# A second layout for the first input weights, and the first loads of x on another queue

### Which function is being tuned?

```python
h = gelu(einsum('bsh,bhi->bsi', x, Wi[e]) + bi[e], approximate=False)   # 512 -> 2048
o = einsum('bsi,bih->bsh', h, Wo[e]) + bo[e]                            # 2048 -> 512
r = o + x
mu = mean(r, -1);  var = mean((r - mu) ** 2, -1)
y = (r - mu) * rsqrt(var + 1e-12) * gamma[e] + beta[e]
y0, y1, y2, y3 = y.reshape(B, 512, 128, 4) along the last axis
out = [y0*ct + y1*st, -y0*st + y1*ct, y2*cp + y3*sp, -y2*sp + y3*cp]    # ct, st, cp, sp: cos and sin of theta[b], phi[b]
```

### Which lines change?

A new input, `first_weights`, holds the `Wi` columns of the first four tiles of every expert once more, laid out by expert, chunk, partition, tile and column. The four tiles' parts of a chunk are 2 KB in a row on each partition. The chunk loads of the first batch read from it; chunk 0 is still loaded in two parts, of one tile and of three. The loads of x chunks 2 and 3 move from SyncE's queue to ScalarE's, so that all four are issued there at the start. The order of the splits on ScalarE and VectorE changes too. The rest of the kernel is as before.

```diff
-def build(nc, xT, x_rows, experts, angles, weights, biases, params, out):
+def build(nc, xT, x_rows, experts, angles, weights, first_weights, biases, params, out):
...
                 tiles = slice(first, first + count)
-                sp.dma_start(w_raw[:, tiles, cols],
-                             weights[e_first, tiles][:, :, cols].rearrange("t p c -> p t c")) \
+                sp.dma_start(w_raw[:, tiles, cols], first_weights[e_first, k][:, tiles, :]) \
                     .then_inc(wi_landed[k] if landed is None else landed, 16)
-
-            def load_x(k):
-                sp.dma_start(x_raw[:, k, :], xT[0][:, k, :]).then_inc(x_landed[k], 16)
 
             load_chunk(0, 0, 1, first_landed)
             load_chunk(0, 1, RING - 1)
-            load_chunk(1)
-            load_x(2)
-            load_chunk(2)
-            load_x(3)
-            load_chunk(3)
+            for k in range(1, KC):
+                load_chunk(k)
             sp.dma_start(expert[:], experts).then_inc(expert_landed, 16)
...
-            for k in range(KC // 2):
+            for k in range(KC):
                 act.dma_start(x_raw[:, k, :], xT[0][:, k, :]).then_inc(x_landed[k], 16)
 
             act.wait_ge(constant_ready, 1)
             act.activation(table_loader[:], minus_half[:], ACT.Gelu)
-            high_x(0, range(1))
+            high_x(0, range(KC // 2))
             high_w_in(0, 0, 1, first_landed)
+            high_x(0, range(2, 3))
             high_w_in(0, 1, RING - 1)
-            for k in range(1, KC):
-                high_x(0, range(k, k + 1))
+            high_w_in(1)
+            high_x(0, range(3, KC))
+            for k in range(2, KC):
                 high_w_in(k)
...
             low_x(0, range(1))
             low_w_in(0, 1, 0, 1)
+            low_x(0, range(1, 2))
             low_w_in(0, 2, 1, RING - 1)
             for k in range(1, KC):
-                low_x(0, range(k, k + 1))
                 low_w_in(k, k + 2)
+                low_x(0, range(k + 1, min(k + 2, KC)))
...
+        "first_weights": Wi[:, :, :RING * P].reshape(E, KC, P, RING, P),
```

### Where does the old version spend its time?

How to read it: one execution, slowest core, us unless ns; L and a number is a source line. 1 busy time by engine, 2 the same in 40 slices (tenths; PEclk the granted TensorE clock), 3 DMA queues, 4 the chain that set the end, 5 groups by cost and what they waited for, 6 DMA issues and landing times.

```text
span 711.7 us, 9332 instructions
## 1 busy us (share of the span) xinstructions
PE 702.0 (99%) x3083; PEld 577.4 (81%) x3083; DVE 436.8 (61%) x591; ACT 327.7 (46%) x437; POOL 114.4 (16%) x150
## 2 busy tenths in 40 slices
PE   8999999999999999999999999999999999999996
PEld 5888888888888888888888888888888888887884
DVE  4544475556854578455775558754586555868657
ACT  5744453445444454444454444444444434543441
POOL 0220010003200041000410004100041000415002
PEclk9999999999999999999999999999999999999998
DMA  6724325353263433535244352543425343263301
GB/s 210 281 89 150 114 92 206 109 187 104 88 220 119 162 104 114 211 103 167 99 159 165 115 180 74 193 152 125 149 99 211 133 141 125 88 237 104 103 16 59
DMA packets 30592, 98.83 MB, mean 139 GB/s; under 512 B 3570, under 2 KB 5746, under 8 KB 29554
## 3 DMA queue, kind: packets, MB, share of 16 engines
q1 hardware_dynamic: 28050, 90.79, 37.3%
q0 software_dynamic: 2240, 7.34, 2.7%
q10 hardware_dynamic: 288, 0.52, 0.2%
HBM read 90.25 MB, written 8.39 MB: 139 GB/s over the span
## 4 chain that ended last, share of the span: by engine, by line
PE 93%; DVE 2%; ACT 1%; DMA 1%; issue 1%; SPq 1%; POOL 1%; DVEq 0%; POOLq 0%; ACTq 0%
PE h_bank L244 16%; PE h_bank L246 16%; PE h_bank L245 16%; PE row_bank L246 15%; PE row_bank L244 15%; PE row_bank L245 15%; DMA w_raw<-weights_dram 1%; DVE h_low L496 1%; ACT squares L472 0%; DVE result L534 0%; DVE rows L653 0%; POOL var_eps L746 0%; POOL rstd L749 0%; SPq L208 0%; DVEq L511 0%
## 5 line engine op out<-in xcount | busy, mean ns | idle before, releaser
L490 DVE TENSOR_TENSOR w_low<-w_raw,w_high 128x1024 fp32r<-128x1024 f32 x124 | 152.7, 1231 | 154.5 <-ACT w_high L374 154.5
L374 ACT CAST w_high<-w_raw 128x1024 fp32r<-128x1024 f32 x124 | 130.7, 1055 | 156.9 <-PE row_bank L246 156.7
L244 PE MATMUL row_bank<-w_high,h_high 128*128 128x512 f32 x512 | 199.2, 389 | 0.0
L245 PE MATMUL row_bank<-w_low,h_high 128*128 128x512 f32 x512 | 199.2, 389 | 0.0
L246 PE MATMUL row_bank<-w_high,h_low 128*128 128x512 f32 x512 | 199.2, 389 | 0.0
L244 PE MATMUL h_bank<-x_high,w_high 128*128 128x512 f32 x504 | 196.5, 390 | 1.0 <-DVE w_low L626 0.5
L246 PE MATMUL h_bank<-x_high,w_low 128*128 128x512 f32 x504 | 196.1, 389 | 0.0
L245 PE MATMUL h_bank<-x_low,w_high 128*128 128x512 f32 x504 | 196.1, 389 | 0.0
L380 ACT ACTIVATE hidden<-h_bank,bias 128x512 f32<-128x512 f32 x128 | 88.3, 690 | 196.3 <-PE h_bank L246 196.3
L496 DVE TENSOR_TENSOR h_low<-hidden,h_high 128x512 fp32r<-128x512 f32 x128 | 93.1, 727 | 103.4 <-ACT h_high L383 103.4
L244 PEld LDWEIGHTS h_bank<-x_high,w_high 128*128 128x128 f32 x504 | 94.7, 188 | 22.4 <-DVE w_low L490 1.3
(11 more groups left out here) (64 smaller groups left out, 262.3 us busy)
## 6 DMA issues: line engine op xcount, KB each, us to landing
w_raw<-weights_dram SPq DMA_DIRECT2D x124, 512.0 KB, 3.3
x_residual<-x_rows_dram SPq DMA_DIRECT2D x8, 1024.0 KB, 5.8
x_raw<-xT_dram SPq DMA_DIRECT2D x30, 256.0 KB, 5.0
out_dram<-result POOLq DMA_DIRECT2D x28, 256.0 KB, 2.4
param<-params_dram SPq DMA_DIRECT2D x8, 768.0 KB, 7.9
w_raw<-weights_dram SPq DMA_DIRECT2D x7, 256.0 KB, 5.5
out_dram<-result SPq DMA_DIRECT2D x4, 256.0 KB, 2.0
x_raw<-xT_dram ACTq DMA_DIRECT2D x2, 256.0 KB, 3.4
```

Of the source, the lines that this page charges most:

```text
L244: pe.matmul(bank, s_high, m_high, start=first, stop=False)
L245: pe.matmul(bank, s_high, m_low, start=False, stop=False)
L374: act.copy(w_high[:, slot if to is None else to, :], w_raw[:, slot, :]) \
L490: dve.tensor_tensor(w_low[:, to, :], w_raw[:, slot, :], as_f32(w_high[:, to, :]), ALU.subtract).then_inc(w_split, 1)
```

### How fast was the old version?

| | before |
|---|---|
| median of 3 runs | 715.42 us (713.49 to 716.12) |
| time of the profiled execution | 713.39 us |
| span of the profiled execution | 711.7 us |
| granted TensorE clock, mean | 0.997 |
| TensorE matmuls busy | 702.0 us, 99% of the span, 3083 matmuls |
| VectorE busy | 436.8 us, 61% |
| ScalarE busy | 327.7 us, 46% |
| 16 DMA engines busy, 4 to 8 us and 8 to 12 us | 0.71 and 0.92 |

### What happened to the run time?

New time over old: 1.0033, so close to no change.

The changed kernel took 715.92 us, the median of 12 executions (714.05 to 717.52). The kernel before, run beside it, took 713.46 us, the median of 12 (712.72 to 716.12). The ratio is 1.0033, with a 95% interval of 1.0023 to 1.0043: slower by about 2.4 us. The 715.42 us of the three times known ahead stood some 2 us too high; two of those three are the slowest of the twelve.

The account below looks back on a forecast made before the run. The prediction took the matmuls to bound the kernel, TensorE being busy for 99% of the span. Up to 1.4 us of waits gone, less 0.5 us for a later start, left 715.4 - 0.9 = 714.5 us, range 712.6 to 716.4 us.

Parts of the forecast that it names:

- -1.4 for the waits: First group's 48 matmuls: 12.5 us against 11.1 us without waits, so up to 1.4 us of TensorE idling goes.
- I take 0.5 us off for a later start.: Start of the kernel: two more x chunks ahead of or beside the first weights could land these later, costing 0.5 us.
- the rival: Start-up: first weights 2 us late behind 1 MB of x, TensorE idles, clock falls; about 718 us; slower by over 0.5%: 0.03.
- The change speeds that transfer: Last weight chunk's load, 5.87 us: x and first weights, 2.1 MB, there at about 9.5 instead of 12 us at 300 GB/s.
- The last chunk is ready at 10.8 us.: Last weight chunk of the first group: landed at about 9.5 us, both splits 1.3 us, so TensorE doesn't wait for it.
- TensorE is gapless behind the first group: After the first group TensorE waits for nothing worth naming, so the gain of about 0.9 us should last to the end.

### Why was the prediction wrong?

**What happened.** The kernel became 2.4 us slower, where a gain of 0.9 us was forecast. The main cause is that two more x chunks, 0.5 MB, were issued ahead of the first weights. These landed 4.79 instead of 2.7 us after their issue, TensorE idled 2.16 instead of 0.59 us before its first product, and its clock fell for some 3.4 us. Without the second layout, with the moved loads and the new order of the splits, the kernel took 715.70 us (ratio 1.0026, 1.0016 to 1.0035); with the moved loads and the layout, but the old order, 715.99 us (1.0031, 1.0011 to 1.0050); with the new layout alone 713.28 us (0.9995, 0.9986 to 1.0005). So the moved loads are what costs.

**The sum in rows.** With 20 matmuls on zeros in place of 11, the 48 products of the first group took 11.25 us, without wait or slow stretch. Before the change they took 12.53 us (5.86 to 18.39), so 1.28 us were lost to waits. After it they took 12.78 us (8.01 to 20.79), and the profile shows no long wait inside, so about 1.53 us are the slow clock. The slow products say the same: nine of them take 3.66 us (8.94 to 12.60), and the same nine take 2.16 us (9.19 to 11.35) in the run with 20 matmuls on zeros, 1.50 us less. The change is thus +2.15 us (later start) - 1.28 us (waits gone) + 1.53 us (clock) = 2.40 us, which is the difference of the spans, 714.1 - 711.7 us. The forecast had 0.5 for the start, -1.4 for the waits and nothing for the clock. Behind the first group both kernels take 693.3 us.

**"I take 0.5 us off for a later start."** This is the step that failed first: the start came 2.15 us later. The prediction saw the added x chunks "ahead of or beside" the first weights and priced them like a mild sharing of the engines. The trace shows that the queue with the older loads is served nearly alone: from 4 to 5 us ScalarE's queue, which carries x, moved 0.29 MB and SyncE's nothing, though SyncE had issued the first weights at 2.75 us. With x chunks 2 and 3 issued only at 4.01 us, behind the first weights, the first product was back at 5.71 us.

**No term for the clock.** This is the second step that failed: the sum put the clock at nothing, and it cost 1.5 us. Its fall stood only in the rival, which had the mechanism right: first weights 2 us late behind 1 MB of x, idling, a slower clock, 718 us, that is 2.6 us above the starting point. The loss was 2.4 us, and the chance given to it was a few per cent. A stretch of 3.43 us behind the long idle time was granted 0.52 of full speed, 1.2 instead of 2.4 GHz, and products lay 0.43 instead of 0.23 us apart. With 20 matmuls on zeros the idle time was 0.90 us, the grant stayed at 1.00, and the kernel took 714.67 us, with the weights just as late. The Trainium skill, "TensorE: Matmul & The Clock Gate", section "What's actually happening", says that the throttled clock is the default and that activity releases it. This trace agrees: 0.52 after 2.16 us of idling, 1.00 again after a stretch of steady products. How long the engine idles doesn't decide alone, though: with the later x loads only issued at 4.01 us it idled 2.37 us in the midst of steady products, and the grant stayed at 1.00. What decides isn't shown.

**"The change speeds that transfer", because rows of 2 KB replace rows of 512 bytes.** The layout did nothing of the kind. Both kernels move 5746 packets below 2 KB, which fits a destination that still holds 512 bytes in a row per tile; longer rows there weren't tried. Nor were such packets the limit. The forecast read 114 to 289 GB/s off the time of the 512-byte rows, but the same row of rates has 344 GB/s at 5.6 us, and the kernel before, from 5 to 6 us, moved 0.31 MB almost wholly in such packets:

```profile
DMA packets 609, 0.31 MB, mean 306 GB/s; under 512 B 20, under 2 KB 606, under 8 KB 609
```

From 7 to 8 us the changed kernel moved 0.34 MB in 683 of them. The rate did rise, from 225 to 282 GB/s between 2.4 and 9.6 us, but not by the layout: with that alone the same slices average 220 GB/s. With the layout and all of x issued at the start, it rose in every kernel profiled; why isn't shown.

**"The last chunk is ready at 10.8 us."** Its split on VectorE ended at 12.9 us (12.21 and 0.69), 0.46 us sooner than before (12.67 and 0.69), not 2.6 us. The forecast had 9.5 us for the landing and 1.3 us for the splits. The chunk landed at about 10.9 us, 5.4 us after its issue, and VectorE, which split other chunks of x and weights without a break from 9.80 us on, took it up only at 12.21 us:

```profile
12.21 0.69 DVE L621 TENSOR_TENSOR w_low<-w_raw,w_high 128x512 fp32r<-128x512 f32 x1
```

The waits went away, as forecast; that this is mostly because TensorE itself came later is argued from the 0.46 us, not shown by a run.

**What held.** TensorE is gapless behind the first group, so what is lost there lasts to the end. The size stays within half a per cent, and 715.92 us lies inside the range, but by luck: the direction against the kernel before is wrong, and the starting point, the median of three, was 2 us too high. Counted from 713.46 us the same range would have ended at 714.4 us.

**What stays open.** How the 2.4 us split depends on the execution. The twelve executions of the changed kernel range over 3.5 us: the fastest took 714.05 us with a mean grant of 0.998, eight took 715.23 to 716.50 us at 0.996, two took 717.2 to 717.5 us at 0.994, and one took 716.68 us at 0.999, which a fall of the clock doesn't explain. Only one of the twelve was profiled; that the slow stretch came in most of them is read from these mean grants. In one execution with the moved loads and without the layout, TensorE idled 1.06 us without a fall. There SyncE issued the weights only at 4.58 us, since it read the expert's number late, and yet they landed at 6.7 us, before the 7.5 us of the changed kernel: with no weights issued until then, x moved 371 GB/s from 4 to 5 us, against 287. Why the older queue is served first isn't shown either, only that it is.

### What carries over to other kernels?

In a start-up of a few microseconds, look at which transfer the first product waits for, and count the bytes issued ahead of it on every queue; a second queue doesn't carry them past one another. A delay of the first product can cost twice, when TensorE loses its clock over it: here 2.15 us of delay and 1.5 us of clock. Matmuls on zeros that reach closer to the new start, with 0.90 us of idling left, saved the second part. The source laid out in longer rows gained nothing here, where the destination kept short ones: compare the packet counts first.

### What did the runs show of the hardware that was not expected?

Two queues of loads did not share the DMA engines evenly. With x issued from 0.84 us and the first weights at 2.75 us, the weights moved nothing from 4 to 5 us and 60 packets against 128 of x from 5 to 6 us. The Trainium skill, "DMA: Bandwidth & Descriptors", section "Rules for kernel authors", says that spreading transfers over the issuing engines gives no bandwidth, since all use the same 16 DMA engines and interleave. The trace agrees on the engines, which were 0.97 busy during the wait; of an interleaving it shows little.

A load written behind ScalarE's activation was issued before that activation ran, at 1.81 us, while the table load went on until 3.0 us. Behind a wait for data, the issue came when the data had landed, at 4.01 us.

The granted clock is shown as 1.00 from the start of the span. Yet the matmuls on zeros begin at a spacing of 0.43 us; their weight loads start at 2.55, 2.98, 3.41 and 3.83 us. That is the spacing of the products in the stretch granted 0.52. At the start of a span the spacing of equal matmuls tells more than that column.
